# A two-pass FFN kernel: the values product of the second pass in three products of rounded parts, and an earlier load of gelu's table

### What is the reference?

```python
x = x + attn_a(layernorm(x))       # causal attention, 4 x 2048 x 256, 16 heads
x = x + ffn(layernorm(x))          # 256 -> 1024 -> 256 with an exact gelu
x = x + attn_b(layernorm(x))       # the part that the change touches
x = x + ffn(layernorm(x))          # the same weights again

def attn_b(x, ...):
    d = jnp.exp(-jnp.exp(time_decay))
    prev = decayed sum of the rows before each row
    v_in = x * time_mix_v + prev * (1.0 - time_mix_v)
    r_in = x * time_mix_r + prev * (1.0 - time_mix_r)
    v = v_in @ Wv.T
    r = sigmoid(r_in @ Wr.T)
    return r * (v @ Wo.T)
```

### What was edited?

The second pass's values product is no longer one product of plain f32 operands but three products of fp32r parts (high x high, high x low, low x high), as the first pass's output product is. ScalarE rounds `v_in` ahead of the seventh gelu, VectorE takes the rest between its sixth and seventh hidden tile. `w_vo` is split once, in the last block of the first pass. At the head of a block's body ScalarE runs gelu on one column, so that gelu's table is loaded there and not at the first gelu. `w_vo` moves to a place in front of the values and its low part is written over it.

```diff
--- before.py
+++ after.py
@@ -1240,11 +1240,15 @@
         x_bias = sb("x_bias", [P, 2, TT, D])
         xn = sb("xn", [P, TT, D])
         gelu = sb("gelu", [P, RAW, BLK])
+        spare = sb("spare", [P, NBLK])
         wo_half, x_t, stats, mean_var, rstd = k.wo_half, k.x_t, k.stats, k.mean_var, k.rstd
 
         mix_t = num[:, 0]
         r_in = num[:, 1]
-        v_in = inv
+        v_in = inv[:]
+        v_high = a_t
+        v_low = a_low
+        vo_high = wo_half[0]
         mix_rows = sb("mix_rows", [P, TT, D])
         diff = sb("diff", [P, CT, BLK])
         state = sb("state", [P, CT, 1 + BLK])
@@ -1288,6 +1292,10 @@
         summed = sem("summed")
         diffed = sem("diffed")
         mixed = sem("mixed")
+        v_split = sem("v_split")
+        v_rest = sem("v_rest")
+        vo_split = sem("vo_split")
+        vo_rest = sem("vo_rest")
         stored = [sem(f"stored{i}") for i in range(2)]
         block = ctx.enter_context(nc.Block())
         tiles = "b (n j p) c -> (b n) p j c"
@@ -1440,6 +1448,14 @@
                 wait(dve, k.inv_stored[z], 16 * ((GROUPS // 2) * UNITS - 1))
                 dve.reciprocal(k.inv_sums[:, z], k.sums[:, z]).then_inc(k.inv_ready, 1)
 
+            def low_half_of_values(b, j):
+                wait(dve, v_split, b * BPS + j + 1)
+                dve.tensor_tensor(v_low[:], v_in, v_high[:], ALU.subtract).then_inc(v_rest, 1)
+
+            def low_half_of_vo():
+                wait(dve, vo_split, 1)
+                dve.tensor_tensor(k.vo_low[:], k.w_vo[:], vo_high[:], ALU.subtract).then_inc(vo_rest, 1)
+
             def low_half_of_context(b, j):
                 t = b * BPS + j
                 wait(dve, copied_a, t + 1)
@@ -1514,9 +1530,13 @@
             def body(first, b, j):
                 after = following(first, b, j)
                 later = after and following(*after)
+                if (first, b, j) == (True, *LAST):
+                    low_half_of_vo()
                 for m in range(HT):
                     if after and not after[0] and m < 4:
                         decay_sum(*after[1:], m)
+                    if after and not after[0] and m == HT - 2:
+                        low_half_of_values(*after[1:])
                     low_half_of_hidden(first, b, j, m)
                     if along(first, b, j) == 0 and m == 1:
                         last_inverse()
@@ -1564,10 +1584,27 @@
                         ins = act.activation(gate[:, 2 * a:2 * a + 2], p_w[:, 2 * a:2 * a + 2], ACT.Sigmoid)
                     ins.then_inc(gate_done, 1)
 
+            def gelu_table(first, b, j):
+
+                if not first:
+                    t = b * BPS + j
+                    act.activation(spare[:, t:t + 1], k.hidden_bias[:, 0:1], ACT.Gelu)
+
+            def high_half_of_values(b, j):
+                wait(act, mixed, 2 * (b * BPS + j) + 2)
+                act.activation(v_high[:], v_in, ACT.Copy).then_inc(v_split, 1)
+
+            def high_half_of_vo():
+                wait(act, w_ready, NBLK)
+                act.activation(vo_high[:], k.w_vo[:], ACT.Copy).then_inc(vo_split, 1)
+
             def gelus(first, b, j, lo, hi):
 
                 t = along(first, b, j)
+                after = following(first, b, j)
                 for m in range(lo, hi + (hi == HT)):
+                    if after and not after[0] and m == HT - 2:
+                        high_half_of_values(*after[1:])
                     if m < HT:
                         wait(act, h_ready, HT * t + m + 1)
                         wait(act, h_low, HT * t + m + 1 - RAW)
@@ -1579,7 +1616,10 @@
 
             def body(first, b, j):
                 after = following(first, b, j)
+                if (first, b, j) == (True, *LAST):
+                    high_half_of_vo()
                 if after:
+                    gelu_table(*after)
                     copy_a(*after)
                 gelus(first, b, j, 0, HT)
                 if after:
@@ -1618,6 +1658,14 @@
                                         start=(c == 0), stop=(c == CT - 1))
                 return ins
 
+            def parts_product(out, left, right):
+                for a in range(TT):
+                    for c in range(CT):
+                        for l, r in HALVES:
+                            ins = pe.matmul(out[:, a], left[l][:, c, a * P:(a + 1) * P], right[r][:, c],
+                                            start=(c == 0 and l + r == 0), stop=(c == CT - 1 and l == 1))
+                return ins
+
             def gate_product(first, b, j):
                 if not first:
                     t = b * BPS + j
@@ -1630,17 +1678,13 @@
                 if first:
                     wait(pe, low_a, t + 1)
                     wait(pe, w_read, t)
-                    for a in range(TT):
-                        for c in range(CT):
-                            for l, r in HALVES:
-                                ins = pe.matmul(p_w[:, a], (a_t, a_low)[l][:, c, a * P:(a + 1) * P],
-                                                wo_half[r][:, c], start=(c == 0 and l + r == 0),
-                                                stop=(c == CT - 1 and l == 1))
-                    ins.then_inc(w_ready, 1)
+                    parts_product(p_w, (a_t, a_low), wo_half).then_inc(w_ready, 1)
                 else:
                     wait(pe, low_b, CT * t)
-                    wait(pe, mixed, 2 * (b * BPS + j) + 2)
-                    rows_product(p_mix, v_in, k.w_vo).then_inc(w_ready, 1)
+                    wait(pe, v_rest, b * BPS + j + 1)
+                    if (b, j) == (0, 0):
+                        wait(pe, vo_rest, 1)
+                    parts_product(p_mix, (v_high, v_low), (vo_high, k.vo_low)).then_inc(w_ready, 1)
 
             def up(first, b, j):
                 t = along(first, b, j)
@@ -1691,7 +1735,8 @@
 
 def memory_map(nc):
     m = Map()
-    m.values = nc.sbuf_base
+    m.square = -(-nc.sbuf_base // 32) * 32
+    m.values = m.square + 2 * 1024
     m.operands = m.values + 64 * 1024
     m.attention_early = m.operands + 32 * 1024 + 12 * 1024
     m.late = m.operands + 32 * 1024
@@ -1707,6 +1752,8 @@
 def shared_tensors(nc, k, w):
 
 
+    k.w_vo = Shelf(nc, k.map.square, k.map.values)("w_vo", [P, CT, D])
+    k.vo_low = Shelf(nc, k.map.square, k.map.values)("vo_low", [P, CT, D], F32R)
     k.v_all = Shelf(nc, k.map.values, k.map.operands)("v_all", [P, UNITS, KB, GH * HD])
     k.x_all = Shelf(nc, k.map.values, k.map.operands)("x_all", [P, NBLK, TT, D])
     even = Shelf(nc, k.map.operands, k.map.late)
@@ -1903,7 +1950,6 @@
         k.hidden_bias = sb("hidden_bias", [P, HT])
         k.channel = sb("channel", [P, 5, CT])
         k.w_r = sb("w_r", [P, CT, D])
-        k.w_vo = sb("w_vo", [P, CT, D])
         k.setup_done = sem("setup_done")
         k.map = memory_map(nc)
         shared_tensors(nc, k, w)
```

### What did one profiled run look like?

How to read it: one execution, slowest core, us unless ns; L and a number is a source line. 1 busy time by engine, 2 the same in 40 slices (tenths; PEclk the granted TensorE clock), 3 DMA queues, 4 the chain that set the end, 5 groups by cost and what they waited for, 6 DMA issues and landing times. The chain is left out here.

```text
span 2701.0 us, 49599 instructions
## 1 busy us (share of the span) xinstructions
PE 2546.6 (94%) x18484; PEld 1594.5 (59%) x18484; DVE 2103.1 (78%) x3093; ACT 1697.6 (63%) x3159; POOL 565.5 (21%) x1208
## 2 busy tenths in 40 slices
PE   3998899999999999999999999899999999999999
PEld 2875334443344334333433343379999998888888
DVE  7667999999999999999999999445454577777774
ACT  4442587777777777777777777744344445455444
POOL 0111121221121212121211122243423221112111
PEclk7997799999999999999999999999999999999999
DMA  6693330332133113312330330431111000000000
GB/s 133 243 305 142 56 57 15 65 61 42 30 61 65 34 38 61 65 21 51 61 61 16 60 61 14 138 98 54 42 43 36 17 1 24 17 17 17 16 16 24
DMA packets 116444, 160.39 MB, mean 59 GB/s; under 512 B 42155, under 2 KB 75694, under 8 KB 110062
## 3 DMA queue, kind: packets, MB, share of 16 engines
q1 hardware_dynamic: 102750, 152.73, 23.1%
q10 hardware_dynamic: 13456, 4.50, 0.8%
HBM read 94.14 MB, written 61.34 MB: 58 GB/s over the span
## 5 line engine op out<-in xcount | busy, mean ns | idle before, releaser
L1068 ACT ACTIVATE prob<-p_score 128x512 f32<-128x512 f32 x2176 | 1132.9, 606 | 372.5 <-PE p_score L1092 372.3
L965 DVE TENSOR_REDUCE part_max<-p_peak 128x2 f32<-128x1024 f32 x896 | 1060.8, 1216 | 80.0 <-PE p_peak L1125 73.8
L1092 PE MATMUL p_score<-q_op,k_op 50*128 50x512 f32 (+3 forms) x2560 | 868.2, 417 | 58.4 <-DVE part_max L965 16.6
L1125 PE MATMUL p_peak<-k_op,q_op 48*128 48x512 f32 (+3 forms) x2560 | 872.8, 436 | 13.1 <-DVE part_max L965 10.4
L1092 PEld LDWEIGHTS p_score<-q_op,k_op 50*128 50x128 f32 x2560 | 405.3, 186 | 582.9 <-DVE part_max L965 322.1
L1148 PE MATMUL p_out<-prob,v_op 128*32 128x512 f32 (+3 forms) x5120 | 587.8, 540 | 0.0
L1125 PEld LDWEIGHTS p_peak<-k_op,q_op 48*128 48x128 f32 x2560 | 401.9, 190 | 28.8 <-DVE part_max L965 24.1
L1666 PE MATMUL d_y<-down_half,d_hidden 128*128 128x256 f32 x3072 | 384.6, 285 | 4.8 <-DVE d_hidden L1460 4.7
L1666 PEld LDWEIGHTS d_y<-down_half,d_hidden 128*128 128x128 f32 x3072 | 373.2, 191 | 6.4 <-DVE d_hidden L1460 5.6
L1654 PE MATMUL d_h<-x_t,up_half 128*128 128x512 f32 x1536 | 362.4, 393 | 9.6 <-ACT d_gelu L1574 6.9
L1654 PEld LDWEIGHTS d_h<-x_t,up_half 128*128 128x128 f32 x1536 | 286.0, 189 | 75.0 <-ACT d_gelu L1574 13.7
(11 more groups left out here) (143 smaller groups left out, 2186.7 us busy)
## 6 DMA issues: line engine op xcount, KB each, us to landing
q_op<-q_parts SPq DMA_DIRECT2D x96, 256.0 KB, 7.8
k_op<-k_parts SPq DMA_DIRECT2D x96, 256.0 KB, 7.8
q_parts<-a_parts SPq DMA_DIRECT2D x32, 512.0 KB, 3.8
k_parts<-a_parts SPq DMA_DIRECT2D x32, 512.0 KB, 5.7
ctx<-o_t SPq DMA_DIRECT2D x64, 256.0 KB, 2.6
x_early<-in_L_attn_a_x SPq DMA_DIRECT2D x16, 512.0 KB, 6.3
num<-ctx SPq DMA_DIRECT2D x64, 128.0 KB
inv_rows<-inv SPq DMA_DIRECT2D x64, 128.0 KB
```

Source lines behind the costliest of these rows:

```text
L965: dve.tensor_reduce(part_max[:, g, 2 * p:2 * p + 2, at], tile, AX.X, ALU.max)\
L1068: act.activation(prob[:, i % ST.PBUF, par, :], p_s[:, ST.place(z, s, par)], ACT.Exp, scale=SCALE)\
L1092: return pe.matmul(out[:, at:at + n], k_op[z][half(par, ROWS), p, kb * P:(kb + 1) * P], q_op[z][half(par, ROWS), p, q0:q0 + n], start=True ...
L1125: return pe.matmul(bank[:, at:at + n], q_op[y][half(par, PROD), p, q0:q0 + P], k_op[y][half(par, PROD), p, key:key + n], start=start, stop ...
```

### What were the times without the change?

| what | value |
|---|---|
| median of 3 runs | 2705.36 us (2701.89 to 2706.33) |
| the profiled execution's own time | 2702.72 us |
| its span | 2701.0 us |
| PE (matmul) busy | 2546.6 us, 94% |
| VectorE busy | 2103.1 us, 78% |
| ScalarE busy | 1697.6 us, 63% |
| GpSimd busy | 565.5 us, 21% |
| mean granted TensorE clock | 0.98 |
| share of the chain that ended last on PE, `down` (L1666) and `up` (L1654) | 14% and 11% |
| ScalarE copy of 128x512 to fp32r in `copy_b` (L1555) | 597 ns each |

### What was expected?

TensorE was taken to bound the second pass's blocks, with VectorE holding back part of the gain. Fourteen blocks at 0.7 us, perhaps 0.6, give about 9 us, plus 1.3 in one more: 10 us, so 2695 us, between 2685 and 2703.

### Faster or slower?

Faster: a run takes 0.51% less time than it did.

| kernel | median | runs | ratio to the kernel before, 95% interval |
|---|---|---|---|
| before | 2704.20 us (2701.89 to 2706.33) | 5 | |
| changed | 2691.02 us (2688.98 to 2693.51) | 5 | 0.9949 [0.9936, 0.9962] |

What follows compares the result with a forecast made beforehand.

Steps and rivals of the forecast that it cites:

- the two savings: Second pass, TensorE: values product as 24 fp32r matmuls saves 0.5 us a block, loading gelu's table early saves 0.75 us.
- the wait between them: Second pass: TensorE wants the values' low part at 2432.9, VectorE has it at 2433.4, so TensorE waits 0.5 us.
- the saving of the product: Values product, second pass: 3.45 us falls to 2.9 us at the pace of `down`, 0.5 us less a block.
- How far the early table moves VectorE: VectorE's unbroken stretch over the hidden tiles comes forward only by the 0.4 us or so that it waited ahead of it.
- restart: TensorE resuming after its wait for VectorE: net gain perhaps 0.6 us a block instead of 0.7.
- The first and the last block: Second pass: the first block gains nothing; the block in front of the last, with no statistics to take, gains 1.3 us.
- The split of the weights: First block of the second pass: it waits for the split of `w_vo`, one reason it gains nothing.
- The way to a slower kernel: Copy and subtraction hold the values product up by over 1.8 us, half a microsecond net in 16 blocks: 2713 us.

### Why the prediction came true, and what was off in it

The forecast was 2695 us, 10 us faster than the 2705.4 us then known; measured were 2691.0 against 2704.2 us, 13.2 us faster. The direction, the two savings and the wait between them were as forecast; the gain was put too low by 3 us. Two things made it so: the saving of the product was priced 0.1 us a block too small, and the forecast's terms were added up too low. How far the early table moves VectorE was put too large by about a third.

**The main cause.** Two savings on TensorE, the engine that bounds a block of the second pass, less a wait for VectorE that they uncover. Gelu's table loaded early takes 0.74 us a block out of the FFN's first half; alone it took the kernel from 2704.9 to 2693.1 us. The values product in three fp32r products takes 0.6 us a block off; alone it gave 2695.9 us. By the traces the second pass gets 11.1 us shorter by the one and 9.95 by the other where nothing waits. Together they would be worth 21 us, and with VectorE's subtraction for the values moved ahead of the row statistics they were (2683.9 us against 2704.9). In the change as made VectorE comes to that subtraction so late that the values product starts 0.65 us a block later; 0.57 us of each block hangs on this order (31.00 against 30.43 us), and 13.2 us are left. One block's budget, from the start of one stage's weight loads to the next's, in us:

| stretch of TensorE | before | changed | forecast difference | measured |
|---|---|---|---|---|
| FFN's first half | 11.52 | 10.78 | -0.75 | -0.74 |
| product with `w_r` (gate), with the wait behind it | 3.46 | 4.11 | +0.5 (0.6 with restart) | +0.65 |
| values product | 3.45 | 2.85 | -0.53 | -0.60 |
| three quarters of the second half | 8.75 | 8.65 | 0 | -0.10 |
| whole block | 31.79 | 31.00 | -0.7 (0.6) | -0.79 |

**The table load.** The forecast read 0.75 us from the idle time in front of the third inner tile, less the ordinary gap. That came within 0.01 us of the 0.74 measured, in part by luck: the forecast's two figures, 0.83 and 0.04 us, give 0.79 and not 0.75. It also held that ScalarE has room for the load behind its last copy. The Trainium skill, "ScalarE: Activation LUTs", section "What ACT_TABLE_LOAD costs", gives about 1283 ns for the load and another 1380 ns of drain for every switch to a different set of functions. The trace has the 1.28 us, but no such drain: the load starts 0.03 us after the copy's end (2409.40 to 2409.43) and the next activation 0.01 us after the load's. An estimate with that page's 2.66 us would end at 2409.40 + 2.66 = 2412.06, just where the next copy starts, and leave ScalarE no room; measured, the load and the one-column activation end at 2410.92 and leave 1.1 us.

**The product.** Its 24 matmuls were priced at the pace of the FFN's second half, 8.80 us for 72, so 2.9 us and 0.5 us less than before. This term was too small. With the split alone and nothing to wait for, the block got 0.62 us shorter (31.79 to 31.17 us), 0.1 us more than forecast, 1.5 us over fifteen blocks. The row that the pace was read from has a long step at its head: 0.215 us from the first weight load to the second, 0.120 from there on. That head belongs to the product in front. The first step is as long as the steps of the stage that ends there: 0.215 behind the plain f32 product, 0.226 in the gate product behind the FFN's inner tiles (their steps are 0.227, its own 0.216), and 0.110 in the inner tiles behind the transposes (0.109). Only ahead of the transposes the border is less clean, with 0.137 us and then 0.103 where the second half has 0.120. The long step reads as the last matmul of the stage in front, still running when the next weights are loaded. By steps, 16 of 0.216 us go, 3.45 us, and 24 of 0.119 come, 2.85 us, which saves 0.60. In the table the long step lies at the head of the second half before (8.75 us, against 8.65); without a wait it lies at the head of the values product (2.95 us), and where TensorE waits there, inside the wait (2.85 us). One plain f32 matmul of this size takes 3.45 / 8 = 0.43 us and one fp32r matmul 0.12, 3.6 times less, so three of them stay below one. The Trainium skill, "FP8 and Floating Point Precision", section "TensorE Precision Notes", says that true FP32 takes four passes through the array; the trace agrees roughly, with 3.6.

**The wait.** The forecast said that VectorE works without a break from its first hidden tile on, that the new subtraction of 1.23 us would be ready 0.5 us too late, and that the restart costs 0.1. It was 0.54 us late, and 0.11 us passed from its end to TensorE's first weight load. Why the parts don't add: counted from the start of the FFN's first half, the early table brings TensorE's demand forward by 0.74 us, but the end of the subtraction by 0.29 only, from 15.07 us with the split alone (2429.71 - 2414.64) to 14.78 with both (2426.54 - 2411.76). The forecast took 0.4, all that VectorE waited ahead of its first hidden tile. But that tile starts only 0.24 us earlier (4.28 against 4.53 us) and is still waited for, 0.2 to 0.3 us: ScalarE rounds it behind the second gelu, which now waits 0.67 us for TensorE. With the split alone the gate product's stretch grows by 0.21 us, with both by 0.65.

**The first and the last block.** The first was said to gain nothing; it gained 0.12 us (31.08 to 30.96), since there TensorE had no table load to wait for before and gets the same product and the same wait. The split of the weights, which the forecast feared there, was done at 2165.3 us, 13 us before its first use at 2178.9. The block in front of the last, which takes no statistics, was put at 1.3 us and gained 1.35, with no wait (3.46 us from gate to values product).

**The sum.** By the starts in the two traces the second pass is 12.65 us shorter: 11.3 in fifteen periods and 1.35 in the last body. The forecast had 10. About 1 us of the difference is its own adding up: 1.28 us a block off TensorE's path less a wait of 0.5 is 0.78 and not 0.7, and 0.68 with the restart and not 0.6, so that its terms give 14 x 0.68 + 1.3 = 10.8 us. That the measured 0.79 us a block is the 0.78 without the restart is luck: the restart was there, and the product's missing 0.1 us made up for it. The rest is the product and the first block. The profiled spans differ by 13.8 us; 1.1 us of that lies ahead of the second pass and can't be put down to the change. Starts of the second pass scatter more than that between kernels with the same instructions up to there: with the split alone, `up` starts at 2164.84 us where the subtraction is late and at 2169.06 us where it is early. So what a part is worth to a tenth of a us is known from the stretches, not from the medians of whole executions.

The way to a slower kernel that the forecast named, copy and subtraction holding each other up for over 1.8 us a block, didn't come: ScalarE's rounding of the values (1.06 us) was ready 2.4 us before VectorE came to it.

### What carries over to other kernels?

When two savings meet on the engine that bounds a stage, write down for each what it demands of the other engines and by how much it moves their supply; the savings add only while the supply keeps up. Before putting new work on an engine that has no gap, look which of its work is wanted last: here 1.8 us of row statistics stood ahead of a subtraction that TensorE was waiting for, and exchanging the two took the kernel from 2691.0 to 2683.9 us. The load of gelu's table cost nothing once it stood where ScalarE waited for TensorE anyway (2.65 us before, 1.14 left after), and one activation on a single column, 0.20 us, put it there.

### What was new about the hardware?

- A stage's first weight load comes while the last matmul of the stage in front still runs: the first step of three stages had the length of the steps in front and not of its own (0.215 against 0.120 us for fp32r behind plain f32, 0.226 against 0.216 for plain f32 behind fp32r of 512 columns). The 72 matmuls of the second half so take 8.75 or 8.64 us, as a plain f32 or an fp32r product stands ahead. A pace is better read from the steps inside a stage than from a row's length divided by its count. These steps speak against a price for changing the operands' type: behind the transposes the inner tiles begin with 0.110 us where their own steps are 0.227. No run tested it by itself.
